# Graph attention over 16 graphs: second head's weights ahead of the statistics, eighth head's sums ahead of the last projection, next projection around the last layer's chain

**Trace summary.** How to read it: one execution, slowest core, us unless ns; L and a number is a source line. 1 busy time by engine, 2 the same in 40 slices (tenths; PEclk the granted TensorE clock), 3 DMA queues, 4 the chain that set the end, 5 groups by cost and what they waited for, 6 DMA issues and landing times.

```text
span 1266.3 us, 30486 instructions
## 1 busy us (share of the span) xinstructions
PE 1127.9 (89%) x12272; PEld 975.4 (77%) x12464; DVE 962.0 (76%) x2169; ACT 704.0 (56%) x1330; POOL 523.0 (41%) x607
## 2 busy tenths in 40 slices
PE   4659998999999999989999999998999999999775
PEld 2547878788787888878787887878888787879664
DVE  5478689696968879697786969688796968878472
ACT  3645756475575646557564755756475575646320
POOL 2433435444443534444353444425344443535310
PEclk9778999999999999999999999999999999999998
DMA  5010100111110011111000111100111110000000
GB/s 178 19 34 18 35 17 19 35 35 35 35 35 18 19 36 33 34 35 35 17 19 34 35 35 35 35 18 19 34 35 35 34 35 18 3 13 7 2 17 17
DMA packets 27962, 37.99 MB, mean 30 GB/s; under 512 B 1456, under 2 KB 18992, under 8 KB 27824
## 3 DMA queue, kind: packets, MB, share of 16 engines
q1 hardware_dynamic: 27824, 36.05, 8.7%
HBM read 27.66 MB, written 8.39 MB: 28 GB/s over the span
## 4 chain that ended last, share of the span: by engine, by line
PE 52%; DVE 26%; issue 11%; ACT 7%; POOL 4%; DMA 0%; DVEq 0%; POOLq 0%; ACTq 0%
PE b_banks L1107 14%; DVE weights L773 10%; PE a_o L1091 9%; PE a_o L1077 4%; PE b_banks L981 4%; PE b_banks L982 3%; PE b_banks L983 3%; ACT SIGN L474 3%; PE b_banks L1128 3%; PE b_banks L1119 2%; PE a_m L973 2%; ACT y_store L422 2%; DVE stats_b L618 2%; PE b_banks L973 2%; POOL X L369 2%
## 5 line engine op out<-in xcount | busy, mean ns | idle before, releaser
L474 ACT ACTIVATE SIGN<-a_g,NEGR 128x512 int8<-128x512 f32 x512 | 309.7, 695 | 20.4 <-PE a_g L1052 18.3
L1107 PEld LDWEIGHTS b_banks<-V,weights 128*128 128x128 f32 x2048 | 237.2, 192 | 3.7 <-issue 1.2
L1107 PE MATMUL b_banks<-V,weights 128*128 128x129 f32 x2048 | 239.1, 275 | 0.9 <-DVE V L744 0.9
L1091 PE MATMUL a_o<-v_store,HIGH 128*128 128x66 bf16 x2048 | 205.8, 194 | 7.4 <-DVE HIGH L756 7.3
L1091 PE MATMUL a_o<-rest_store,HIGH 128*128 128x66 bf16 x2048 | 205.4, 194 | 0.0
L1091 PE MATMUL a_o<-LOW,HIGH 128*128 128x66 bf16 x2048 | 205.0, 194 | 0.0
L1091 PEld LDWEIGHTS a_o<-LOW,HIGH 128*128 128x128 fp8e4 x2048 | 192.2, 97 | 0.0
L1091 PEld LDWEIGHTS a_o<-rest_store,HIGH 128*128 128x128 fp8e4 x2048 | 192.0, 97 | 0.0
L1091 PEld LDWEIGHTS a_o<-v_store,HIGH 128*128 128x128 fp8e4 x2048 | 191.0, 97 | 0.0
L773 DVE SCALAR_TENSOR_TENSOR weights<-b_banks,SC_b,MASK 128x512 f32<-128x512 f32 x256 | 173.9, 740 | 0.3 <-PE b_banks L1052 0.3
L756 DVE TENSOR_TENSOR HIGH<-SIGN,MASKT 128x512 int32<-128x512 int32 x128 | 120.9, 944 | 40.2 <-ACT SIGN L474 40.2
(11 more groups left out here) (167 smaller groups left out, 2450.4 us busy)
## 6 DMA issues: line engine op xcount, KB each, us to landing
ADJ<-in_adj_dram SPq DMA_DIRECT2D x16, 1024.0 KB, 5.5
X<-in_x_dram SPq DMA_DIRECT2D x16, 512.0 KB, 3.9
out_dram<-OUT SPq DMA_DIRECT2D x16, 512.0 KB, 3.0
V<-in_L_gnn_W_dram SPq DMA_DIRECT2D x2, 512.0 KB, 8.3
WP<-in_L_gnn_W_proj_dram SPq DMA_DIRECT2D x1, 256.0 KB
weights<-in_L_gnn_W_att_dram SPq DMA_DIRECT2D x1, 256.0 KB
weights<-in_L_gnn_att_dst_dram SPq DMA_DIRECT2D x1, 256.0 KB, 8.9
weights<-in_L_gnn_att_src_dram SPq DMA_DIRECT2D x1, 256.0 KB, 8.8
```

Source lines behind the costliest of these rows:

```text
L474: ins = act.activation(SIGN[h % 2][:, b, :], a_g.t[:], ACT.Sign, bias=NEGR[:, b, h:h + 1])
L1091: ins = pe.matmul(bk.t[:, at:at + 2 * C0], HIGH[h % 2][:, j, b * P:(b + 1) * P].bitcast(F8), PARTS[k][:, j, h], start=(j == 0 and k == 0), ...
L1107: ins = pe.matmul(bk.t[:, at:at + F1 + 1], W[(p + h) % 2][:, j, b * P:(b + 1) * P], V1[:, j, h, :], start=(j == 0), stop=(j == NB - 1))
```

**Starting point.**

- median of three runs: 1269.23 us (1267.04 to 1272.43)
- profiled execution: 1268.12 us, span 1266.3 us
- busy share of the span: TensorE 89%, VectorE 76%, ScalarE 56%, GpSimd 41%
- granted TensorE clock: 0.977 on the mean of the span
- chain that ended last: TensorE 52%, VectorE 26%, issue 11%, ScalarE 7%, GpSimd 4%
- one joint, 601.7 to 675.2 us: 73.5 us; TensorE busy 68.8, VectorE 58.3, ScalarE 43.9, GpSimd 32.5
- four-head weights (L773): 740 ns for each of four operations, 2.72 us from the first's start to the last's end
- projection of the next graph (L1000), four blocks: 3.62 us
- sums of one eight-head head (L1091): 1.5 us

**Reference program.**

```python
def gat_layer(x, mask, W, a_src, a_dst, bias, concat):
    xl = (x @ W).reshape(B, N, H, F)
    asrc = jnp.einsum('bnhf,hf->bnh', xl, a_src)
    adst = jnp.einsum('bnhf,hf->bnh', xl, a_dst)
    e = jax.nn.leaky_relu(asrc[:, :, None, :] + adst[:, None, :, :], 0.2)
    attn = jax.nn.softmax(jnp.where(mask[..., None], e, -1e9), axis=1)
    out = jnp.einsum('bsdh,bshf->bdhf', attn, xl)
    return (out.reshape(B, N, H * F) if concat else out.mean(axis=2)) + bias

# x (16, 512, 256) f32, adj (16, 512, 512) int32
# first layer: 8 heads of 32, attention over each row's neighbours
h = jnp.maximum(_layernorm(x), 0.0)
xh = (h @ W_proj).reshape(B, N, 8, 32).transpose(0, 2, 1, 3)
scores = leaky_relu(a_src(xh)[..., None] + a_dst(xh)[:, :, None, :] + b_att, 0.2)
att = softmax(where(adj > 0, scores, -1e30), axis=-1)
x = x + relu(att @ xh).transpose(0, 2, 1, 3).reshape(B, N, 256)
# second layer: 4 heads of 128 with ELU, then one head of 256
h = jnp.maximum(_layernorm(x), 0.0)
mask = (adj > 0) | eye(N)
g = jax.nn.elu(gat_layer(h, mask, W1, att_src1, att_dst1, b1, concat=True))
x = x + gat_layer(g, mask, W2, att_src2, att_dst2, b2, concat=False)
```

**Modification.** Only the order of calls in the engines' `joint` functions changes; no operation is added, removed or resized. VectorE: weights of head 1 and of the third eight-head head go ahead of the next graph's statistics, the eighth head's weights ahead of the bounds, and the outputs of the second half of the eight-head layer ahead of the last layer's top. ScalarE: the eighth head's signs and all head sums go ahead of the exponentials. TensorE: the spread for head 1 goes ahead of the first sums; the last Y transpose goes behind the sums of the sixth head; the eighth head's sums go ahead of the last projection; the next graph's projection is spread around the spreads of top and gate.

```diff
--- before.py
+++ after.py
@@ -539,21 +539,19 @@
                         normalize("a", nx, X[px], (2, 3))
                 if NX:
                     h_transposed("a", nx, 0, a_m, 1)
+                if NX:
+                    h_transposed("a", nx, 1, a_m, 2)
                 if Bt:
                     elu_exp(nb, 3)
-                if NX:
-                    h_transposed("a", nx, 1, a_m, 2)
-                if A:
+                if A:
+                    signs(na, 7)
                     head_sums(na, 5)
-                    signs(na, 7)
                     head_sums(na, 6)
+                    head_sums(na, 7)
                 if NX:
                     row_exps("a", nx, a_m, 3)
                 if Bt:
                     column_exps(nb)
-                if A:
-                    head_sums(na, 7)
-                if Bt:
                     for b in (3, 0, 1, 2):
                         values2(nb, b)
                 if NX:
@@ -858,19 +856,19 @@
                     weights_b(nb, pb, 0)
                 if A:
                     weights_a(na, 1)
+                    lonely(na)
                 if Bt:
                     values1(nb, 2)
                     values1(nb, 3)
-                if A:
-                    lonely(na)
+                    weights_b(nb, pb, 1)
+                if A:
+                    weights_a(na, 2)
                 if NX:
                     dve.wait_ge(x_in[px].sem, x_in[px].after(nx, 16 - 8 * px))
                     statistics("a", nx, X[px])
-                if A:
-                    weights_a(na, 2)
                 for h in range(H1):
                     if Bt:
-                        if h + 1 < H1:
+                        if 1 < h + 1 < H1:
                             weights_b(nb, pb, h + 1)
                         if h >= 1:
                             elu(nb, h - 1)
@@ -887,15 +885,17 @@
                     outputs0(na, 0)
                 if Bt:
                     elu(nb, 3)
+                if A:
+                    weights_a(na, 7)
                 if NX:
                     if not started(nx):
                         fold("a", 0)
                         fold("a", 1)
                     bounds("a", nx, a_m, 3)
-                if A:
-                    weights_a(na, 7)
                 if NX:
                     mask(nx)
+                if A:
+                    outputs0(na, 1)
                 if Bt:
                     top_c(nb)
                     differences_c(nb)
@@ -904,7 +904,6 @@
                 if Bt:
                     weights_b(nb, pb, H1)
                 if A:
-                    outputs0(na, 1)
                     dve.wait_ge(s_x1.sem, s_x1.after(na, 2))
                     statistics("b", na, X1[pa])
                 if NX:
@@ -1154,34 +1153,36 @@
                 if Bt:
                     project1(nb, 2)
                     project1(nb, 3)
+                if Bt:
+                    spread_b(nb, 1)
                 if A:
                     spread_a(na, 2)
                     sums0(na, 0)
                     sums0(na, 1)
                 for h in range(H1):
-                    if Bt:
+                    if Bt and h:
                         if h + 1 < H1:
                             spread_b(nb, h + 1)
-                        if h:
-                            transpose_y(nb, h - 1)
+                        transpose_y(nb, h - 1)
                     if A:
                         spread_a(na, h + 3)
                     if NX and h == H1 - 1:
                         transpose_h("a", nx, 0, a_m, 0)
                     if Bt:
                         sums1(nb, pb, h)
-                    if Bt and h == H1 - 1:
-                        transpose_y(nb, h)
                     if NX and h == H1 - 1:
                         transpose_h("a", nx, 1, a_m, 1)
                     if A and h == H1 - 1:
                         spread_a(na, 7)
                     if A:
                         sums0(na, h + 2)
+                    if Bt and h == H1 - 1:
+                        transpose_y(nb, h)
                 if NX:
                     score_rows("a", nx, a_m, 2)
                 if A:
                     sums0(na, 6)
+                    sums0(na, 7)
                 if Bt:
                     pe.wait_ge(s_gt.sem, s_gt.after(nb, H1))
                     if not started(nb):
@@ -1190,15 +1191,17 @@
                         project2(nb, b)
                 if NX:
                     transpose_scalars("a", nx, a_m, 3, a_m, 3)
+                if NX:
+                    project0(nx, 0)
                 if Bt:
                     spread_top_c(nb)
-                if A:
-                    sums0(na, 7)
+                if NX:
+                    project0(nx, 1)
                 if Bt:
                     spread_gate_c(nb)
                 if NX:
-                    for b in range(NB):
-                        project0(nx, b)
+                    project0(nx, 2)
+                    project0(nx, 3)
                     transpose_mask(nx)
                 if Bt:
                     sums2(nb, pb, (0, 1))
```

**Outcome.** Change in run time: -1.6%.

The changed kernel takes 1247.35 us (median of four, 1246.91 to 1250.01) against 1268.13 us for the kernel before on the same chip: a ratio of 0.984, 95% interval 0.981 to 0.987, or some 21 us less.

A forecast was written before the change was run, and what follows sets the result against it. TensorE was taken to bound the steady state, busy 68.8 of 73.5 us a joint. Terms 1.3 + 0.7 - 0.3 + 0.9 = 2.6 us, times 15 joints 39 us, about two thirds kept: 1244 us, range 1226 to 1263.

The forecast's parts named there:

- Early part: Weights beside GpSimd's additions in place of stalled statistics: TensorE's waits of 0.8 and 0.6 us mostly go, minus 1.3 us.
- Middle part: Last Y transpose loses its 1.3 us wait, sums behind the eighth head's signs wait 0.6 us: net minus 0.7 us.
- Tail: Around the gate and last layer's sums: net plus 0.3 us; at the normalized rows' transposes the 0.9 us wait goes.
- the 39 us: Whole kernel: the forecast saving of 2.6 us a joint times 15 joints.
- The cut by a third: On the summed saving: about two thirds kept, as new waits of some tenths are likely, giving 1244 us.
- The way to the other side: Eighth head's signs and weights delay sums and bounds: 3 us a joint lost against 2 gained, about 1284 us; slower 0.08.

The follow-up runs named there:

- the early part alone: Kernel before, with only VectorE's head 1 and third eight-head weights and small test ahead of statistics, TensorE's head 1 spread ahead of first sums: 1246.24 us.
- the late part alone: Changed kernel with the early moves undone; moves of the eighth head, last Y transpose, outputs and projection stay: 1267.34 us, ratio 1.001.

**Why the prediction was right on the gain, and where its sum was off.**

**The main cause: a GpSimd stall taken off VectorE.** Before the change the next graph's statistics ran on VectorE while GpSimd made a large multiplication and a large addition (1.90 and 2.35 us). A 4-element operation of the statistics took 2.24 us and ended with the addition. Head 1's weights and the output of the first four-head head stood behind it, and TensorE waited 0.84 us for head 1's weights and 0.62 us for that output in every full joint. Now head 1's weights, which read PSUM and run at 2.71 us beside the two, stand there, and the statistics come when GpSimd is done (0.17 us for the same operation). The small VectorE test that lets GpSimd start was moved ahead as well; the prediction did not name that call. With this part of the change alone the kernel took 1246.24 us, as with all of it, 1247.35 us; the kernel before took 1265.99 us beside the first and 1268.13 us beside the second. With the changed order kept, but that test put back just ahead of the statistics, so that GpSimd's two large operations ran beside them again, it took 1278.12 us, 31 us more: the 2.25 us operation was back, and with it a wait of 1.5 us, as long as the 0.84 and 0.62 us before the change. (That kernel also starts GpSimd's combination of the head sums later, so not all of the 31 us need be the stall; the wait of 1.5 us in each joint is.) Where the test stands thus decides whether the stall is there. So it is the removal of the stall that pays, and not that the weights stand earlier: ahead of the first output VectorE has the same work in either order, and only its length differs. The Trainium skill, page "SBUF — State Buffer", section "Who interferes with whom", says that a VectorE instruction with two inputs in SBUF contends with a GpSimd instruction that reads SBUF, while one with at most one SBUF input and outside the 2-port modes, in which VectorE uses both pairs of its SBUF ports, does not. The trace agrees: the stretched operation has both inputs in SBUF; the layer-norm statistics, with one, kept 1.39 us beside the multiplication.

**Early part, said to give 1.3 us a joint: right, a little low.** The two waits of 0.84 and 0.62 us went whole, and with the early part alone the joint was 71.6 us for 73.2, 1.6 us less. That the weights would not be stretched beside the two large operations rested on little: in the full joints before the change they had stood beside small GpSimd operations only (0.41 to 1.40 us each), and beside both large ones once, in the joint after them (2.73 us). It held in every joint after.

**Middle part, said to give 0.7 us: this step failed.** The wait of 1.3 us for the last Y went, as said. The wait for the eighth head's weights was put at 0.6 us and measured 1.4. Two things were missed. The weights operation now falls beside GpSimd's subtraction and takes 1.64 us where it took 0.67: the same stall that the prediction had read from the statistics, made anew somewhere else. Without these 0.97 us some 0.4 us of the wait would be left, by an estimate from these numbers; no run takes the stretch away and leaves the order. And the transpose of the next graph's features, once hidden behind the wait for Y, now waits 0.3 us for the bank that ScalarE empties. The net of this part is a loss of 0.4 us by the waits (1.3 less 1.4 and 0.3), not a gain of 0.7. The wait hangs on TensorE's order: the last Y stood behind the sums of the sixth head (1.5 us), and with it the exponential, and behind the exponential the eighth head's signs and weights. With that one transpose put back ahead of those sums, the wait of 1.4 us was gone and the kernel took 1224.48 us, 23 us less than the changed one, although the weights operation was still stretched (1.57 us).

**Tail, said to cost 0.3 us and to give 0.9: right in kind, the gain mis-sized.** The wait for the gate is 0.8 us (0.94 before), that for the last layer's weights 0.25 us (0.6 was said), and the wait for the normalized rows is gone in all joints but one (1.7 us in all, 11.6 before). But that wait was 0.9 us only in the joint it was read from; in thirteen of fourteen it was 0.5. So this part gave 0.5 us and cost 0.1.

**The sum.** 2.6 us a joint was forecast, 1.6 measured, and the early part alone accounts for it: 1.5 us of waits from it, a loss of 0.4 from the middle and a gain of 0.4 from the tail. The full joints are 14 and not 15, which makes the 39 us 36. Without the early part the change took 1267.34 us against 1265.99: nothing (ratio 1.001, 1.000 to 1.003). The cut by a third to 1244 us stood in for the waits that came, and so the time lay near (1244 for 1247.35 us). That closeness is in part luck: the two thirds were a guess, not a term read from a row.

**A term that was left out: the start.** The first of the last layer's exponentials comes 2.5 us later than before (159.3 for 156.8 us). With the early part alone it comes 1.4 us late and with the late part alone 5.2, so the parts don't add up here, and the cause stays open. One delay can be seen in the first joint with an eight-head layer, where no four-head weights can stand in the gap: the third head's weights took 2.15 us beside GpSimd's addition (after 2.8 us of waiting for sums), and the signs of the fifth head began at 56.66 us for 54.15. But they began at 56.09 us, nearly as late, in the kernel with the last Y put back ahead, whose first exponential was only 0.6 us late. Over the 13 intervals between exponentials of full joints the gains add up to 23.0 us; less this start, 20.5 are left, near the measured 21.

**The way to the other side** that was named, a loss from the eighth head's signs and weights, was the right place. The wait of TensorE's sums cost 1.4 us a joint where 3 were named for this way in all, and it ate the gain of the late part, not that of the early one. VectorE's busy time shows the same: it fell from 962.0 to 935.6 us with the early part alone, and only to 961.1 with the whole change, where the eight-head weights took 16 us more (143.1 us in all for 126.9).

**What to carry to other kernels.**

When an operation of a few elements takes microseconds, look at what GpSimd runs beside it: put into that stretch VectorE work with an operand in PSUM, and see that the two-operand SBUF work lands clear of GpSimd, also where the new order moves it. When a transfer between engines is pushed behind filler to hide a wait of 1.3 us, follow the whole chain behind it (here Y, exponential, signs, weights, sums): a filler of 1.5 us moved all of it, and the wait came back at its end. Price each part of a combined reordering alone; here one part carried all, and one call in the other part held back a further 23 us. And read a wait in several joints before it goes into a sum: the 0.9 us came from a joint that was 0.3 us longer than most.

**What the runs showed of the hardware that was not expected.**

The stretch works in the other direction as well. In the changed kernel GpSimd's 132-element product takes 1.95 us beside VectorE's conversion of the mask, and 0.41 us in most other places:

```profile
655.99 1.21 DVE L827 TENSOR_SCALAR MASK<-ADJ 128x2048 bf16<-128x2048 int32 x1
```

```profile
654.11 0.41 POOL L361 TENSOR_TENSOR GLOWS<-LOWS,SC_a 128x132 f32<-128x132 f32 x1
...
655.52 1.95 POOL L361 TENSOR_TENSOR GLOWS<-LOWS,SC_a 128x132 f32<-128x132 f32 x1
```

The slow one ends at 657.47 us, 0.3 us after the conversion. All fifteen products beside this conversion took 1.94 or 1.95 us. By the records they begin 0.5 us ahead of the conversion; why, no run shows. On VectorE the length of the stretch followed what GpSimd still had to do, not the size of the stretched operation: 4 elements were held for 2.2 us, and the eight-head weights, 0.67 us alone, ended some 0.55 us after GpSimd's operation both when they took 1.23 us (beside XM) and when they took 1.57 us (beside the subtraction).
